# Attention loop of a fused block: two projections ahead of the maxima's transpose instead of behind it

## The edit

In the second head's list of TensorE, the projections 1, 2 and 3 of pair n + 2 and the maxima's transpose of pair n + 1 change places with their neighbours. In the list of ScalarE the copy of that transpose moves from ahead of the exponentials of piece 4 to behind the copies of projections 2 and 3. Nothing is added or removed.

```diff
@@ TensorE, second_head
                     if more:
                         max_piece(n + 1, 0, 5)
+                    if ahead:
+                        project(n + 2, 1)
                     if n > 0:
                         turn_outputs(n - 1, 1)
+                    score_piece(n, 1, 4)
                     if ahead:
-                        project(n + 2, 1)
-                    score_piece(n, 1, 4)
+                        project(n + 2, 2)
                     weigh_values(n, 0, (3,))
+                    if ahead:
+                        project(n + 2, 3)
                     if more:
 
                         pe.wait_ge(mt_copied, 2 * n + 2)
                         if n > 0:
                             pe.wait_ge(at_lo, 2 * n)
                         turn_maxima(n + 1, 0)
-                    if ahead:
-                        project(n + 2, 2)
                     score_piece(n, 1, 5)
-                    if ahead:
-                        project(n + 2, 3)
                     weigh_values(n, 0, (4, 5))
@@ ScalarE, second_head
                     if ahead:
                         project_hi(n + 2, 1)
-                    if n + 1 < NP:
-                        max_row(n + 1, 0)
                     exponentials(n, 1, 4)
 ...
                     if ahead:
                         project_hi(n + 2, 2)
                         project_hi(n + 2, 3)
+                    if n + 1 < NP:
+                        max_row(n + 1, 0)
                     exponentials(n, 1, 5)
```

## The computation

```python
def _L0_attn_ref(tokens, norm_w, Wq, Wkv, Wout, Wg):
    x = rmsnorm(tokens, norm_w)
    q = x @ Wq
    k, v = jnp.split(x @ Wkv, 2, axis=-1)
    q, k, v = map(split_heads, (q, k, v))
    sim = jnp.einsum('bhid,bhjd->bhij', q, k) * SCALE
    sim = jnp.where(causal_mask, -jnp.finfo(sim.dtype).max, sim)
    attn = jax.nn.softmax(sim, axis=-1)
    out = jnp.einsum('bhij,bhjd->bhid', attn, v)
    out = jax.nn.sigmoid(x @ Wg).transpose(0, 2, 1)[..., None] * out
    return out.transpose(0, 2, 1, 3).reshape(b, n, DIM_INNER) @ Wout

h = _L0_tok_ref(x, L0_tok_W, L0_tok_gamma)
h = jnp.concatenate([h, txt], axis=1)
h = h + _L0_attn_ref(_layernorm(h), ...)
h = h + _L0_ffn_ref(_layernorm(h), ...)   # router, top-k rows of 8 experts, gelu
```

## Where the time went without the edit

| | before |
|---|---|
| median of 3 runs | 1147.24 us (1146.92 to 1151.85) |
| the profiled execution | 1147.78 us, span 1146.0 us |
| mean granted clock of TensorE | 0.971 |
| TensorE (PE) busy | 1056.2 us, 92% |
| VectorE (DVE) busy | 816.4 us, 71% |
| ScalarE (ACT) busy | 707.6 us, 62% |
| GpSimd (POOL) busy | 655.4 us, 57% |
| chain that ended last | PE 66%, DVE 18%, ACT 5%, issue 4%, DMA 3%, POOL 2% |

### Profiler output for the unedited kernel

The page is one execution under the profiler, slowest core; times in us unless marked ns, Lnnn a source line. Parts: engine busy times, 40 slices in busy tenths (PEclk is TensorE's granted clock), DMA queues, the critical chain, the costliest instruction groups (busy, mean ns, idle before and its releaser), DMA issues.

```text
span 1146.0 us, 27261 instructions
## 1 busy us (share of the span) xinstructions
PE 1056.2 (92%) x10313; PEld 901.9 (79%) x10313; DVE 816.4 (71%) x2351; ACT 707.6 (62%) x1626; POOL 655.4 (57%) x670
## 2 busy tenths in 40 slices
PE   7888998999999999999899998998889999799996
PEld 3556887788787778878678776776789999799996
DVE  4456668767768867776888899888575799366651
ACT  1266665667656567655566765567666767386862
POOL 2357655666655556655555665456916886554433
PEclk7899999999999999999999999999899999899998
DMA  6153211323432122343111132224225755665552
GB/s 168 42 129 74 69 43 43 75 58 62 99 94 56 38 55 54 73 104 90 43 45 43 43 75 76 66 51 119 67 79 167 200 152 143 168 166 150 154 139 28
DMA packets 85565, 103.08 MB, mean 90 GB/s; under 512 B 19674, under 2 KB 78954, under 8 KB 85434
## 3 DMA queue, kind: packets, MB, share of 16 engines
q1 hardware_dynamic: 66846, 78.45, 25.5%
q0 software_dynamic: 10080, 16.28, 7.1%
q10 hardware_dynamic: 8508, 6.61, 2.7%
HBM read 50.67 MB, written 12.73 MB: 55 GB/s over the span
## 4 chain that ended last, share of the span: by engine, by line
PE 66%; DVE 18%; ACT 5%; issue 4%; DMA 3%; POOL 2%; SPq 0%; ACTq 0%; DVEq 0%; POOLq 0%
PE pj_b L787 29%; PE mx_b L787 5%; PE st_b L787 5%; PE mx_b L815 4%; DVE mx_b L1594 4%; PE st_b L833 4%; PE st_b L837 4%; PE o_b L858 3%; PE o_b L862 3%; PE o_b L860 3%; DVE mx L1597 2%; PE tr_b L873 1%; PE st_b L836 1%; POOL p_lo L688 1%; DMA img<-in_x 1%
## 5 line engine op out<-in xcount | busy, mean ns | idle before, releaser
L688 POOL TENSOR_TENSOR p_lo<-p,p_hi 128x512 f16<-128x512 f32 (+1 forms) x384 | 396.8, 1046 | 310.2 <-ACT p_hi L1296 307.9
L1295 ACT ACTIVATE p<-st_b 128x512 f32<-128x512 f32 (+1 forms) x384 | 207.7, 541 | 135.7 <-PE o_b L862 69.6
L1296 ACT ACTIVATE p_hi<-st_b 128x512 f16<-128x512 f32 (+1 forms) x384 | 208.5, 543 | 0.0
L1594 DVE CUSTOM_DVE_ANT_0 mx_b<-mx_b,mask_q 128x128 f32<-128x128 f32 (+3 forms) x384 | 164.0, 467 | 17.2 <-PE mx_b L815 17.0
L837 PE MATMUL st_b<-query_max,key_max 65*128 65x512 f16 (+3 forms) x512 | 158.0, 309 | 0.0
L833 PE MATMUL st_b<-query_both,key_both 128*128 128x512 f16 (+3 forms) x512 | 148.9, 310 | 3.5 <-ACT p_hi L1296 2.7
L858 PE MATMUL o_b<-v_hi,p_hi 128*128 128x65 f16 x1344 | 142.5, 196 | 8.3 <-DVE heads_out L1619 4.6
L858 PEld LDWEIGHTS o_b<-v_hi,p_hi 128*128 128x128 f16 x1344 | 124.7, 99 | 23.5 <-DVE heads_out L1619 12.4
L815 PE MATMUL mx_b<-key_both,query_both 128*128 128x512 f16 (+3 forms) x512 | 125.6, 310 | 18.7 <-DVE mx L1594 8.2
L860 PE MATMUL o_b<-v_lo,p_hi 128*128 128x64 f16 x1344 | 141.5, 194 | 0.0
L862 PE MATMUL o_b<-v_hi,p_lo 128*128 128x65 f16 x1344 | 141.4, 195 | 0.0
(11 more groups left out here) (205 smaller groups left out, 2981.9 us busy)
## 6 DMA issues: line engine op xcount, KB each, us to landing
w_raw<-in_L_ffn_w SPq DMA_DIRECT2D x60, 512.0 KB, 5.2
query_both<-cut_q_hi SPq DMA_DIRECT2D x128, 96.0 KB, 2.2
query_max<-cut_q_lo SPq DMA_DIRECT2D x64, 96.0 KB, 2.2
key_both<-cut_k_hi SPq DMA_DIRECT2D x62, 96.0 KB, 2.2
key_both<-cut_k_lo SPq DMA_DIRECT2D x62, 96.0 KB, 2.2
key_max<-cut_k_hi SPq DMA_DIRECT2D x62, 96.0 KB, 2.2
ffn_rows<-xn SPq DMA_DIRECT2D x4, 768.0 KB, 4.2
w_raw<-in_L_ffn_w ACTq DMA_DIRECT2D x4, 512.0 KB, 4.2
```

Of the source, the lines that this page charges most:

```text
L688: pool.tensor_tensor(p_lo[:, hd, at:at + w], p32[:, e % RING32, 0:w], p_hi[:, hd, at:at + w], ALU.subtract).then_inc(p_lo_done, 1)
L1295: act.activation(p32[:, e % RING32, 0:w], st_b[:, i % 2, 0:w], ACT.Exp, scale=SCALE)
L1296: act.activation(p_hi[:, hd, at:at + w], st_b[:, i % 2, 0:w], ACT.Exp, scale=SCALE).then_inc(st_free, 1)
L1594: r = dve.tensor_tensor_reduce(scores, scores, mask_q[:, 512 - w:512], 1.0, MASKED, ALU.add, ALU.max, mx[:, hd, col:col + 1])
```

## Forecast, written ahead of the run

The prediction took TensorE to bound the pair loop (1056.2 of 1146.0 us busy). It summed 1147 + 55 (late row) - 12 (waits given back) + 4 (bank waits) = 1194 us, range 1170 to 1211.

## Timing with the edit

The kernel now needs 2.0% more time.

The changed kernel takes 1173.85 us (median, 1168.83 to 1179.63) against 1148.23 us of the kernel before in the same session: 25.6 us more, ratio 1.0202 with a 95% interval of 1.0164 to 1.0239.

A forecast was written before the change was run, and what follows sets the result against it.

The forecast's parts named there:

- the row leaves later while TensorE has less work to cover its way: Pair loop: row of maxima 2.55 us late in pairs without value projection, with 1.8 us of TensorE cover left; slower, chance 0.92.
- the row's path in the kernel before had no slack: Maxima's transpose to next pair's first score: DMA takes 3.48 us, landing just as TensorE arrives after about 3.9 us of work.
- the 55 us: Late row over 30 pairs with projections: 11 x 2.55 + 15 x 1.63 + 4 x 0.71 us lost.
- The prediction's own case for the other side: Row's DMA about 1.5 us elsewhere, late only without value pieces; waits given back outweigh it: 1143 us; within 0.5% had 0.04.
- the last two projections would wait little for their banks, 4 us: TensorE's earlier third and fourth projections may wait for banks whose low parts VectorE takes late; estimated 4 us lost.
- VectorE's waits would give 12 us back: Maxima's transpose waits less for joined maxima (6.8 us over 28 pairs), VectorE catches up, weight loads hide better; 12 us gained.

## Afterwards

### Why the prediction held in direction and range, and where its sum was off

The change puts three of TensorE's four projections of the next-but-one pair ahead of other work: one ahead of the outputs' transposes, the last two ahead of the transpose of the next pair's maxima. The main cause of the 25.6 us is two waits of TensorE: 17.0 us over the loop, where there was none, for the PSUM banks of the last two projections, 13.4 of them before the last one; and 12.6 us, where it was 0.8, for the DMA that brings the row of maxima. With the outputs' transposes alone put back the kernel took 1159.08 us, with the row's transpose and copy alone put back 1161.44 us, and with both 1143.01 us, against 1147.04 us before and 1173.85 us changed.

**That the kernel would be slower, because the row leaves later while TensorE has less work to cover its way: right.** The first score waits for the row in the pairs without a value projection at their end: nine such waits between 100 and 780 us, 0.85 to 0.89 us each, 7.8 of the 12.6 us. Most of the rest is at the loop's ends: 2.2 us where the DMA landed late, and 1.5 us in the last pair, where it was 0.6 and where ScalarE now copies the row behind the exponentials of piece 4.

**That the row's path in the kernel before had no slack: wrong, and with it the largest term.** The prediction took 3.48 us for the row's DMA from one pair of the chain of waits, and had it land just as TensorE arrived. In the changed kernel every such wait between 100 and 780 us ends 1.75 to 1.80 us after the DMA's issue. The chain of waits shows a DMA only where someone waits for it, and the pair that was read was the only one of 28 in which someone did: it was the exception (3.52 us from issue to score), picked because it showed a wait. By the semaphore updates in the trace of the kernel before, 56 of its 64 rows landed 1.71 to 1.81 us after their issue, six took 1.9 to 2.8 us, and two 3.48 us, this one among them. In the other 27 pairs the score started 3.8 to 6.0 us after the transpose. The path takes 0.60 us to the issue and 1.76 us from there, 2.36 us, so there was 1.4 us of slack even in the pairs without a value projection. The rule by which the loss should be worked out is: 1.05 us twice and 0.27 us for ScalarE's copy, less that slack, which comes to about 0.9 us in 11 pairs, 10 us; the 55 us became a measured rise of 11.8. The prediction's own case for the other side was this very mechanism, with about 1.5 us for the DMA; its 1143 us failed because it had the bank waits at 4 us and 12 us given back, where 17.0 and 4.6 us were measured.

**That the last two projections would wait little for their banks, 4 us: wrong, it was 17.0 us, the larger half.** The prediction looked at VectorE, which takes the low part. That alone comes to 3.6 us, six waits of projection 2, close to the estimate. It did not name the step that costs the other 13.4 us: projection 1 passes the outputs' transposes in TensorE's list, and in ScalarE's list it still stands behind them. In a pair of the changed kernel ScalarE stands idle 1.74 us for these transposes, the last 0.53 us with the projection ready, then copies them, does two exponentials, and gets to the projection 1.86 us after it was done. With the copy of projection 1 moved ahead in ScalarE's list alone, and TensorE's list untouched, the kernel took 1154.89 us, and of the last projection's 23 waits one was left. The Trainium skill, "Perfetto Trace Analysis", section "Matmuls", advises that independent matmul groups rotate through PSUM banks so that the evacuation of one overlaps the matmuls of the next; this trace agrees, with a condition: the two banks do rotate here, and TensorE still waits 0.59 us where the evacuation is held up by something else in the evacuating engine's list.

**That VectorE's waits would give 12 us back: too much.** The wait of the maxima's transpose for VectorE's joining of the maxima of the pieces was 8.5 us before and 9.2 us after; all but 0.4 us of it before, and all of it after, belongs to the transpose of the other head, which is unchanged. Only the transposes' waits for the low part of the outputs shrank, from 5.8 to 1.2 us, and little of that is a gain: three waits of 0.65 us went over to projection 2, which waits 0.98 us in the same three pairs, and 2.3 us was a single wait behind one slow instruction of VectorE (2.93 us in the kernel before, 1.57 in the changed one).

So 55 - 12 + 4 = 47 us was forecast where 11.8 + 17.0 - 4.6 = 24 us are seen in the waits and 25.6 us in the times. That 1173.85 us lies inside the range of 1170 to 1211 us, near its lower end, is luck: the error in the DMA (55 us for 11.8) and the one in the banks (4 us for 17.0) are of opposite sign.

### What to carry to other kernels

Where two engines work through lists in order and hand over at several places, moving an item in one list can need the same move in the other: ask of each result that now comes earlier what the consumer's list has in front of it. Take the latency of a transfer from several pairs in which someone waits for it, not from the one that the chain of waits shows; a path on which only one pair in 28 waits has slack in the rest, and the start of the consumer less the known length of the path gives it. A projection that is ready earlier gains nothing by itself; here its early place cost the row its cover and the bank its time.

### What the runs showed of the hardware

A DMA of 1.5 KB from SBUF to SBUF on SyncE's queue let its waiter start 1.75 to 1.80 us after its issue began, of which the issue instruction takes 0.71 us. It landed far later a few times: 3.48 us after the issue twice in the kernel before (issued at 363.21 and 459.62), and 3.01 us once in the changed kernel (76.24), where the first score waited 2.15 us. The row goes out in six packets of 256 bytes. Each of these three times five of them moved within 0.06 us of each other and the sixth 0.5 to 0.9 us later, within 0.02 us of the end of a 16 KB transfer of the instruction queue: at 461.90, where that transfer ran from 460.81 to 461.92. That the packet stood behind this transfer is what the times suggest; no run took it away. Beside other rows such a transfer ran without delaying them, as at 471.67. The DMA queues of the kernel before from 459 to 464 us (packets, MB, share of 16 engines):

```profile
q1 hardware_dynamic: 230, 0.29, 24.0%
q8 instruction: 1, 0.02, 1.4%
```

The Trainium skill, "DMA: Bandwidth & Descriptors", section "Anatomy of one DMA — SWDGE (gpsimd) path", states a fixed cost of about 2.0 us for a DMA issued by GpSimd; this row, which SyncE issues, is a little under that, and the 3.48 us which the prediction took is far above both.

The granted clock of TensorE over the first 55 us was 0.81 in one profiled execution and 0.97 in another, for the same instructions up to the first maxima's transpose, and that transpose came 5.7 us later in the first. Of the six profiled executions here five began at 0.81 to 0.88 and only the changed kernel's at 0.97. A comparison of two spans should begin behind such a stretch.
